# Spreads issued by ScalarE, B's rows loaded on a slot's release, relu shared: three edits in a conv, feed-forward and scan kernel

**Profile.** One profiled execution on the slowest core, in us unless ns is written; L12 is line 12 of the kernel. 1 busy time (PEld: TensorE's weight loads), 2 busy tenths in 40 slices (PEclk: granted clock), 3 DMA queues, 4 the chain that ended last, 5 costly groups with the idle time before them and its releaser, 6 DMA issues. The chain is left out here.

```text
span 9843.2 us, 158806 instructions
## 1 busy us (share of the span) xinstructions
PE 7560.3 (77%) x38534; PEld 4012.6 (41%) x38534; DVE 7685.6 (78%) x10627; ACT 5994.3 (61%) x9862; POOL 6224.4 (63%) x5957
## 2 busy tenths in 40 slices
PE   7999999999565777777777777777777777777665
PEld 5777777777342232332323233232222223222244
DVE  4555555564895888888888888888888888888898
ACT  3544444444564666666666666666666666666465
POOL 0111111110784888888888888888888888888787
PEclk9999999999766888888888888888888888888666
DMA  2120221210322444444444444444444444444322
GB/s 40 33 39 14 38 39 27 38 26 13 92 93 76 130 126 134 124 137 129 130 134 126 135 124 136 131 128 135 127 135 125 134 133 127 136 125 133 97 92 89
DMA packets 759906, 979.87 MB, mean 100 GB/s; under 512 B 295737, under 2 KB 394810, under 8 KB 759450
## 3 DMA queue, kind: packets, MB, share of 16 engines
q1 hardware_dynamic: 759450, 975.39, 35.2%
HBM read 664.61 MB, written 109.05 MB: 79 GB/s over the span
## 5 line engine op out<-in xcount | busy, mean ns | idle before, releaser
L1285 DVE TENSOR_TENSOR_SCAN mamba_state<-mamba_ps,mamba_carry,mamba_inflow 128x512 f32<-128x512 f32 x3072 | 3732.2, 1265 | 170.1 <-ACT mamba_ps L1425 166.5
L1576 POOL TENSOR_TENSOR mamba_state<-mamba_state,mamba_c_all 128x1536 f32<-128x1536 f32 x1024 | 3522.9, 3440 | 188.2 <-POOL mamba_carry L1571 188.2
L1425 ACT ACTIVATE mamba_ps<-mamba_spread,mamba_a_neg 128x512 f32 (+1 forms) x3072 | 1976.4, 682 | 841.9 <-DVE mamba_state L1285 724.3
L1665 PE MATMUL mamba_ps<-mamba_state,mamba_fold 128*64 128x512 f32 x6144 | 1676.4, 645 | 87.2 <-POOL mamba_state L1576 87.2
L482 POOL COPY conv_staged<-conv_wide 64x240 f32 x640 | 285.3, 446 | 2109.9 <-PE conv_ps L506 1712.1
L1555 POOL TENSOR_TENSOR mamba_inflow<-mamba_spread,mamba_b_all 128x512 f32<-128x512 f32 x1024 | 1301.9, 1271 | 197.2 <-DMA mamba_spread<-mamba_raw 197.2
L1269 DVE TENSOR_TENSOR mamba_inflow<-mamba_spread,mamba_ps 128x1024 f32<-128x1024 f32 x1024 | 1250.3, 1221 | 156.7 <-DVE mamba_state L1285 50.0
L1619 PE MATMUL mamba_ps<-mamba_u_t,mamba_w_taps 96*64 96x512 f32 x2304 | 873.8, 719 | 364.2 <-ACT mamba_u_t L1361 213.1
L408 ACT ACTIVATE conv_slope<-conv_ps,conv_coef 128x500 f32<-128x500 f32 x960 | 730.2, 767 | 574.1 <-PE conv_ps L515 527.4
L283 DVE TENSOR_TENSOR conv_poly<-conv_ps,conv_slope 128x500 f32<-128x500 f32 x960 | 647.4, 678 | 537.2 <-ACT conv_slope L408 535.4
L1665 PEld LDWEIGHTS mamba_ps<-mamba_state,mamba_fold 128*64 128x64 f32 x6144 | 488.2, 145 | 1169.2 <-issue 918.4
(11 more groups left out here) (127 smaller groups left out, 10941.0 us busy)
## 6 DMA issues: line engine op xcount, KB each, us to landing
mamba_b_all<-bc_rows SPq DMA_DIRECT2D x2048, 128.0 KB, 2.8
mamba_c_all<-bc_rows SPq DMA_DIRECT2D x2048, 128.0 KB, 2.9
mamba_spread<-mamba_raw SPq DMA_DIRECT2D x768, 256.0 KB, 4.0
mlp_tok<-x SPq DMA_DIRECT2D x256, 192.0 KB, 2.4
conv_raw<-in_x SPq DMA_DIRECT2D x16, 1536.0 KB, 16.0
conv_image<-in_x SPq DMA_DIRECT2D x32, 768.0 KB, 9.0
x<-conv_image SPq DMA_DIRECT2D x32, 768.0 KB, 7.4
x<-mlp_tok SPq DMA_DIRECT2D x128, 192.0 KB, 1.9
```

The costliest lines, as they stand in the source:

```text
L1285: v.tensor_tensor_scan(state[:, i % STATES, j, :], ps[:, DECAY_BANK + j, :], inflow[:, i % 2, j, :], start, ALU.mult, ALU.add).then_inc(st ...
L1425: ins = s_.activation(ps[:, DECAY_BANK + j, :], spread_of(n, i % 2, 0)[:, j, :], ACT.Exp, scale=a_neg[:, j, i // 2:i // 2 + 1])
L1576: g_.tensor_tensor(state[:, i % STATES, :, :], state[:, i % STATES, :, :], c_all[:, i % C_SLOTS, :].unsqueeze(1).to_broadcast([128, JB, T] ...
L1665: ins = t.matmul(ps[64 * b:64 * b + 64, j, :], fold[:], state[:, (pair * 2 + b) % STATES, j, :], start=False, stop=pair == N // 2 - 1)
```

**Timings so far.**

| what | value |
|---|---|
| median of 3 runs | 9825.99 us (9824.95 to 9838.23) |
| profiled execution, its span | 9845.37 us, 9843.2 us |
| busy: TensorE, VectorE, ScalarE, GpSimd | 7560.3, 7685.6, 5994.3, 6224.4 us |
| 3400 to 9200 us (scan layer): VectorE, ScalarE, GpSimd busy of 5800 | 5037.72, 3934.01, 4781.13 us |
| 9400 to 9843 us (last feed-forward): VectorE, ScalarE, GpSimd busy of 443 | 398.31, 267.67, 357.93 us |
| granted TensorE clock: scan layer, last feed-forward | 0.87, 0.69 |
| spread of delta and dx, 768 issues by SyncE's queue | 256 KB each, 4.0 us to landing |

**Task.**

```python
def _qlinear(x, W, b):
    y = q_acc(jnp.einsum('bsk,nk->bsn', q_mul(x), q_mul(W)))
    return q_acc(y + q_mul(b))
...
h = jax.nn.relu(_qlinear(x, W1, b1))
y = _qlinear(h, W2, b2)
...
delta = jax.nn.softplus(jnp.einsum('blr,dr->bld', dt, W_dt) + b_dt)
A = -jnp.exp(A_log)
dA = jnp.exp(delta[..., None] * A)
dBu = delta[..., None] * Bm[:, :, None, :] * xc[..., None]
def step(h, inp):
    dA_t, dBu_t, C_t = inp
    h = dA_t * h + dBu_t
    y = jnp.einsum('bdn,bn->bd', h, C_t)
    return (h, y)
```

**Modification.** In the scan layer the issue of the spreads moves from SyncE (steps 10 to 12) to ScalarE (steps 11 to 13, four issues a step, ahead of the step's delta copy and decays). B's rows are loaded once both readers of their slot are done, ahead of the wait for the product with C. The first block's "back" operation moves from step 9 to step 8, the load of tokens from step 15 to step 9. In the feed-forward the third block's relu runs on ScalarE, r_16 has two slots, and the result goes to a tile of its own with four slots, so that a load doesn't wait for a store. The edit touches no line of the convolution.

```diff
@@ -636,6 +637,7 @@
 
         ps = ctx.enter_context(nc.psum_tensor(f"{name}_ps", [128, 8, BANK], F32))
         tok = sb("tok", [128, U, PER, C])
+        result = sb("result", [128, R_SLOTS, PER, C])
...
@@ -715,7 +723,8 @@
             def store(q, k):
                 g, s = q * U + k, k % U
                 sp.wait_ge(result_ready, g + 1 + SEED)
-                sp.dma_start(out_g[bass.ds(g, 1)].rearrange("g p i c -> (g p) i c"), tok[:, s, :, :]).then_inc(stored[s % 2], 16)
+                sp.dma_start(out_g[bass.ds(g, 1)].rearrange("g p i c -> (g p) i c"), result[:, s % R_SLOTS, :, :]
+                             ).then_inc(stored[s % R_SLOTS], 16)
...
@@ -724,22 +733,20 @@
             def body(q, k):
 
                 store(q, k)
-                sp.wait_ge(stored[(k - 1) % 2], (q * (U // 2) + (k + 1) // 2) * 16)
-                load(q, k + U - 1)
-
+                load(q, k + U)
...
@@ -780,11 +787,12 @@
                 g, s = q * U + k, k % U
                 dve.wait_ge(h16_ready, (g + 1) * HB)
                 dve.wait_ge(hq_ready, g + SEED)
-                for j in range(HB):
-                    own.mark(v.tensor_scalar(r_16[:, j, :], h_16[:, s % 2, j, :], b1_q[:, j:j + 1], 0.0, ALU.add, ALU.max))
+                for j in range(HB - 1):
+                    own.mark(v.tensor_scalar(r_16[:, s % 2, j, :], h_16[:, s % 2, j, :], b1_q[:, j:j + 1], 0.0, ALU.add, ALU.max))
                 own.wait()
                 dve.wait_ge(o16_ready, g + 1)
-                v.tensor_copy(h_q[:, s % 2, :, :], r_16[:], saturate=False).then_inc(hq_ready, 1)
+                dve.wait_ge(r16_ready, g + 1)
+                v.tensor_copy(h_q[:, s % 2, :, :], r_16[:, s % 2, :, :], saturate=False).then_inc(hq_ready, 1)
...
@@ -821,6 +829,13 @@
                 act.wait_ge(hidden_ready, g * HB + j + 1)
                 s_.copy(h_16[:, k % 2, j, :], ps[:, H_BANK + j, :]).then_inc(h16_ready, 1)
 
+            def relu(q, k):
+
+                g, j = q * U + k, HB - 1
+                act.wait_ge(h16_ready, (g + 1) * HB)
+                s_.activation(r_16[:, k % 2, j, :], h_16[:, k % 2, j, :], ACT.Relu, bias=b1_q[:, j:j + 1]
+                              ).then_inc(r16_ready, 1)
...
@@ -850,6 +866,8 @@
                     to_h16(q, k, 2)
                 if has(g, 2):
                     to_o16(q, k - 2)
+                if has(g, 0):
+                    relu(q, k)
...
@@ -876,8 +894,10 @@
                 pool.wait_ge(result_ready, g + 1)
                 nc.gpsimd.tensor_tensor(y_16[:, s % 2, :, :], o_16[:, s % 2, :, :],
                                         b2_q[:].unsqueeze(1).to_broadcast([128, PER, C]), ALU.add).then_inc(y16_ready, 1)
+                pool.wait_ge(stored[s % R_SLOTS], (q * (U // R_SLOTS) + k // R_SLOTS + 1) * 16)
+                settle(pool)
                 pool.wait_ge(y16_ready, g + 1 + SEED)
-                nc.gpsimd.tensor_tensor(tok[:, s, :, :], tok[:, s, :, :], y_16[:, s % 2, :, :],
+                nc.gpsimd.tensor_tensor(result[:, s % R_SLOTS, :, :], tok[:, s, :, :], y_16[:, s % 2, :, :],
                                         ALU.add).then_inc(result_ready, 1)
...
@@ -1169,15 +1189,6 @@
                     sp.dma_start(c_all[64 * q:64 * q + 64, i % C_SLOTS, :], row_of(m, i, 2 * N, q)
                                  ).then_inc(c_loaded[i % C_SLOTS], 16)
 
-            def spread_out(m, j):
-                sp.wait_ge(delta_ready, m * JB + j + 1)
-                sp.wait_ge(dx_ready, m * JB + j + 1)
-                for b in range(2):
-                    for q in range(2):
-                        sp.dma_start(spread[64 * q:64 * q + 64, bass.ds(m % 2, 1), b, :, j, :]
-                                     .rearrange("p s a t -> p (s a) t"),
-                                     raw[64 * b:64 * b + 64, :, j, :]).then_inc(spread_loaded[j], 16)
...
@@ -1186,17 +1197,25 @@
             for i in range(C_SLOTS):
                 load_b(0, i)
                 load_c(0, i)
-            for j in range(JB):
-                spread_out(0, j)
             sp.wait_ge(b_copied, 1)
             sp.wait_ge(inflow_2_ready, 1)
             load_b(0, C_SLOTS)
 
             def body(n, first, last):
                 for i in range(N):
+                    ahead = i + C_SLOTS + 1
                     if i == N - C_SLOTS - 1 and not last:
                         sp.wait_ge(bc_stored, (n + 2) * 16)
                         settle(sp)
+                    if ahead < N or not last:
+                        sp.wait_ge(inflow_2_ready, n * N + i + 2)
+                        settle(sp)
+                        sp.wait_ge(b_copied, n * N + i + 2)
+                        settle(sp)
+                        if ahead < N:
+                            load_b(n, ahead)
+                        else:
+                            load_b(n + 1, ahead - N)
...
@@ -1204,17 +1223,11 @@
                         load_c(n, i + C_SLOTS)
                     elif not last:
                         load_c(n + 1, i + C_SLOTS - N)
-                    if i < N - C_SLOTS - 1:
-                        load_b(n, i + C_SLOTS + 1)
-                    elif not last:
-                        load_b(n + 1, i + C_SLOTS + 1 - N)
                     if i == 5 and not last:
                         store_bc(n + 1)
-                    if i in (10, 11, 12) and not last:
-                        spread_out(n + 1, i - 10)
                     if i == 7 and not first:
                         store(n - 1)
-                    if i == 15 and not first and not (isinstance(n, int) and n + SLOTS - 1 >= COUNT):
+                    if i == 9 and not first and not (isinstance(n, int) and n + SLOTS - 1 >= COUNT):
                         sp.wait_ge(stored, n * 32)
                         sp.wait_ge(tokens_loaded, (n + SLOTS - 1) * 32)
                         load(n + SLOTS - 1)
...
@@ -1407,6 +1420,15 @@
                 act.wait_ge(delta_summed, m * JB + j + 1)
                 s_.copy(pos[:, j, :], ps[:, BANK_7, :]).then_inc(delta_ready, 1)
 
+            def spread_out(m, j):
+                act.wait_ge(delta_ready, m * JB + j + 1)
+                act.wait_ge(dx_ready, m * JB + j + 1)
+                for b in range(2):
+                    for q in range(2):
+                        act.dma_start(spread[64 * q:64 * q + 64, bass.ds(m % 2, 1), b, :, j, :]
+                                      .rearrange("p s a t -> p (s a) t"),
+                                      raw[64 * b:64 * b + 64, :, j, :]).then_inc(spread_loaded[j], 16)
...
@@ -1477,6 +1501,8 @@
                             to_log(n + 1, BLOCKS_1_2, 2)
                     if i == 5 and not last:
                         silu_of_gate(n + 1)
+                    if i in (11, 12, 13) and not last:
+                        spread_out(n + 1, i - 11)
                     if i in (10, 11, 12) and not last:
                         to_delta(n + 1, i - 10)
...
@@ -1499,9 +1525,9 @@
                         if i == 7:
                             to_v(n + 1, 2)
                         if i == 8:
+                            to_back(n + 1, BLOCK_0, 1)
                             to_e(n + 1, BLOCKS_1_2, 2)
                         if i == 9:
-                            to_back(n + 1, BLOCK_0, 1)
                             to_back(n + 1, BLOCKS_1_2, 2)
...
```

More of the change, by code:

```diff
@@ L624, in quantized_mlp @@
     U = 8
+    R_SLOTS = 4
     SEED = 2
@@ L650, in quantized_mlp @@
         h_16 = sb("h_16", [128, 2, HB, GROUP], F16)
-        r_16 = sb("r_16", [128, HB, GROUP], F16)
+        r_16 = sb("r_16", [128, 2, HB, GROUP], F16)
         h_q = sb("h_q", [128, 2, HB, GROUP], E5M2)
@@ L670, in quantized_mlp @@
         loaded = [sem(f"tokens{s}_loaded") for s in range(U)]
-        stored = [sem("even_stored"), sem("odd_stored")]
+        stored = [sem(f"result{s}_stored") for s in range(R_SLOTS)]
         stats_ready = sem("stats_ready")
@@ L680, in quantized_mlp @@
         h16_ready = sem("h16_ready")
+        r16_ready = sem("r16_ready")
         hq_ready = sem("hq_ready")
@@ L685, in quantized_mlp @@
         result_ready = sem("result_ready")
+        settled = sem("settled")
         dve_own = sem("dve_own")
@@ L698, in over_steps, with settle @@
                 step(0, g, g)
+        def settle(eng):
+            eng.sem_inc(settled, 1)
         def has(g, lag):
@@ L726, in body @@
                 store(q, k)
-                sp.wait_ge(stored[(k - 1) % 2], (q * (U // 2) + (k + 1) // 2) * 16)
-                load(q, k + U - 1)
+                load(q, k + U)
+            for s in range(R_SLOTS):
+                sp.sem_inc(stored[s], 16)
             before()
-            store(0, 0)
             last = GROUPS - U
@@ L734, in _ @@
             with sp.Fori(0, turns) as q:
-                for k in range(1, U + 1):
+                for k in range(U):
                     body(q, k)
-            for k in range(1, 1 + last % U):
-                body(turns, k)
-            for g in range(last + 1, GROUPS):
```

(8 more changed lines are left out.)

**Forecast.** The prediction took VectorE to bound the scan layer and the feed-forward layers, with GpSimd limiting the latter's gain. It summed 9826 - 205 (scan layer) - 100 (feed-forwards) to 9520 us, range 9330 to 9700.

**Effect.** About level: a run takes 0.46% less time than it did.

The kernel takes 9788.83 us (9773.31 to 9791.88, 5 runs) against 9827.63 us before: ratio 0.9954, 95% interval 0.9939 to 0.9969. That is 39 us less, where some 306 were forecast. Single runs of one kernel differ by up to 24 us (before: 9820.25 to 9843.85 in a series of 13), so a difference of under some 20 us between the medians of two series says little.

| stretch | before | after | difference |
|---|---|---|---|
| start to the first dx (convolution, first feed-forward, start of the scan layer) | 3123.0 | 3096.1 | -26.9 us |
| first dx to the scan layer's last result | 6150.9 | 6153.3 | +2.4 us |
| last result to the end (last feed-forward) | 569.3 | 540.6 | -28.7 us |

The account below looks back on a forecast made before the run.

Parts of the forecast that it names:

- 205 us: Scan layer: 3.2 us a chunk remain as gain, 64 x 3.2 = 205 us.
- The wait of 5.4 us ahead of the first dx vanishes: Scan layer: VectorE's wait ahead of the first dx, 5.7 us a chunk, should vanish with the earlier back operation.
- The spreads' late landing costs 1.56 us a chunk: Scan layer: spreads leaving SyncE land late and cost VectorE 1.56 us at the next chunk's first step.
- Issuing a spread holds ScalarE's queue as long as SyncE's, about 3.4 us for four: Scan layer: if ScalarE's queue is held like SyncE's, steps 11 to 13 grow by 3.4 us each.
- this costs VectorE 5.9 us of waits in steps 11 to 14: Scan layer: following decay and delta, issuing on ScalarE gives waits of about 1.7, 2.6 and 1.6 us.
- B's earlier rows and the moved token load cure a wait of 0.70 us: Scan layer: loading B's rows and the tokens earlier removes a wait of 0.70 us.
- Together about 8 to 9 us of waits a chunk go: Scan layer: waits ahead of dx, for late spreads and for loads together, about 8 to 9 us a chunk, go.
- 3.2 remain as gain: Scan layer: after the waits caused by issuing on ScalarE, 3.2 us a chunk remain as gain.
- The other two cases: Scan layer: issue nearly free on ScalarE, 9180 us; issue of 1.6 us rather than 0.84, near 9900 us.
- The feed-forwards' 100 us: Feed-forward layers: one relu (0.38 us) and the statistics' wait (0.31 us) leave VectorE, 256 x 0.4 = 100 us.
- The limit set by GpSimd, 3.85 us a group: Feed-forward layers: GpSimd, 81% busy, stops the gain near 3.85 us a group, from 4.27 us.

**Why the prediction was right or wrong.**

It was right that the kernel gets faster, and wrong in size: 9788.83 us against 9520 forecast, which is 39 us less where 306 were expected. The scan layer was to give 205 us and gave nothing (6150.9 us before, 6153.3 after, in the traces). The main cause: loading tokens and rows of B earlier, booked as a small gain, made the scan layer some 100 us slower, for it gave back waits ahead of a chain through TensorE that nobody had counted, and lengthened that chain. One by one:

- **The wait of 5.4 us ahead of the first dx vanishes with the back operation in step 8: right.** With that one line alone the kernel took 9615.68 us against 9826.47, 211 us less, the largest effect of the whole change. It didn't give the full 5.7 us a chunk but 3.5: the first of delta's three sums now runs early, TensorE idles 4.5 us until the first dx, and its second sum takes 6.60 instead of 3.71 us (the first two matmuls 2.04 instead of 1.10), so 3.0 us of waits a chunk stay ahead of the second and third dx.
- **The spreads' late landing costs 1.56 us a chunk, which their issue by ScalarE cures: the wait went, but not by this.** The back operation's earlier place alone took ScalarE's wait for spreads from 105.2 to 18.8 us, so the move had next to nothing left to gain and only its price to pay.
- **Issuing a spread holds ScalarE's queue as long as SyncE's, about 3.4 us for four: right. That this costs VectorE 5.9 us of waits in steps 11 to 14: near as a sum by luck, and too high as a price.** Four issues took 3.59 us on ScalarE's queue, and the waits in one chunk were 2.18, 2.09 and 0.91 us where 1.7, 2.6 and 1.6 had been worked out. But with the issues back on SyncE and all else kept, 1.97 and 0.76 us of them were still there, from delta's slow sum, and the kernel was 129 us faster (9659.55 us): the issues cost 2.0 us a chunk. The Trainium skill, "DMA: Bandwidth & Descriptors", section "Issuing engines are not separate DMA queues", calls the sequencer's time for initiating a DMA usually small relative to the DMA itself; here it was 0.9 us an issue against 4.5 us to landing, and it lay in front of work that another engine waited for.
- **"B's earlier rows and the moved token load cure a wait of 0.70 us": wrong in sign, and the term that cost most.** Booked at 64 x 0.70 = 45 us of gain, the two loads cost the scan layer 79 us (tokens) and, on top, 21 us (B's rows) in the traces. Either load alone brings the stall that does it: with the spreads issued by SyncE and B's rows late the waits ahead of the scans were 4.8 us a chunk, with only the tokens late in the kernel after the stall ahead of step 7 was 3.90 us; with the back operation alone, and neither load, all waits ahead of the scans were 1.9 us a chunk.
- **"Together about 8 to 9 us of waits a chunk go", of which 3.2 remain as gain: wrong, and this is the step that failed.** It took every other wait as staying what it was, and left one path out: behind step 4, ScalarE's silu, then on TensorE the products dbc (which gives dt, B and C), skip (xc times D), fold (adds up the products of the states with C) and v (the first product for delta), and again ScalarE, must end before the decays of step 7. In the kernel before VectorE arrived there only 0.5 us early, because it had waited 1.9 us for the results on the way. With rows of B and tokens loaded early this wait of 1.9 us disappeared (112.5 us in the profile), and the chain itself grew by 1.46 us, since TensorE now idled 3.80 instead of 1.74 us ahead of dbc and ran it at the lower clock (granted 0.72 in that stretch, 1.00 before). The stall ahead of step 7 went from 0.5 to 3.9 us: 1.9 us of that only moved there, 1.46 us a chunk or 93 us in 64 chunks are a loss. That the clock is part of it is shown by four filler matmuls in that idle time, which made the kernel 117 us faster (9671.62 us) and cut the stall to 2.33 us. That the chain is what VectorE waits for shows where v alone was moved ahead of skip and fold: the stall ahead of step 7 was gone, though another of 5.6 us then stood ahead of step 8, and the kernel took 9975.72 us. Why the early loads let TensorE idle longer is read from the timelines (ScalarE no longer waits for B's row in step 3) and not shown by a run.
- **The sum itself doesn't come out.** 5.7 + 1.56 + 0.70 are 7.96 us, and less 5.9 they leave 2.1 us a chunk or 132 us, not 3.2 and 205. The rest of the 205 us is made up so, in the scan layer's stretch of the traces: the back operation with the spreads' wait, 7.26 us a chunk or 465 us forecast, gave 215; the issues, 378 us forecast, cost 118, as most of the waits that were put down to them are what the back operation leaves; these two misses nearly cancel, by luck. The loads missed by 45 + 100 us and the sum by 73. The other two cases were off as well: an issue of 1.6 us would add 4 x 0.76 us in three steps of 64 chunks, 584 us, which is about 10100 and not 9900 us; and issues that cost ScalarE nothing couldn't have given 9180 us, as without them on ScalarE the kernel still took 9659.55 us.
- **The feed-forwards' 100 us: half.** They gave 27 and 29 us in the traces. One relu less was to be worth its 0.38 us a group and the gone wait 0.31; with the relu back on VectorE the kernel took 9813.16 us, 24 us slower (0.1 us a group) than with it on ScalarE and 13 us faster than the kernel before. The term that was mis-sized is the relu's duration, taken as fixed: 430 ns before, 555 with three relus and no wait, 719 with two. In the timeline the relus run beside GpSimd's adds and end just behind them. The Trainium skill, "SBUF — State Buffer", section "Who interferes with whom", says that VectorE in its two-port modes, which casts and tensor_scalars can enter, and GpSimd share a port pair that one of them holds for the whole instruction; by that rule the time freed on VectorE would be spent at the lock until GpSimd's adds are through, and the trace agrees (two relus from 9604.74 to 9606.42, GpSimd's adds from 9604.36 to 9606.27). The lock itself was not isolated by a run.
- The limit set by GpSimd, 3.85 us a group, was not reached: a group takes 4.07 us, and GpSimd still idled 0.36 us of it ahead of its first add, mostly for ScalarE's eviction. No run tests this limit.

By the times of the runs the change is: -211 us for the back operation, about -55 for the feed-forwards, about +83 for the tokens' early load, +16 for B's rows, +129 for the spreads on ScalarE, together -38 us; measured -39. These are steps from one kernel to the next, so their sum must come out and proves nothing, and the shares of the two loads depend on the order in which they are taken.

**What to carry to other kernels.**

Work out for each wait that a change removes by how much the next chain misses its deadline, and count the waits that hide it: a wait upstream is worth only the distance to the next thing that ends as late. Ask also what TensorE does in the time that falls free, for a product behind a longer idle time can take half as long again, and a few useless matmuls there can be worth something: four gave 117 us here, eight cost 41. A DMA issue belongs on a queue that nobody waits for: 0.9 us an issue is more than an activation of 512 columns (0.68 us). Ask whether one part of a change already cures what another is for, as the back operation did with the late spreads. And when a change has several parts, time each part alone, since here one line was worth 211 us and the rest took back 172.

**What the runs showed of the hardware.**

- TensorE's matmuls at two speeds, by what went before: dbc 2.79 us behind 1.74 us of idle time and 4.25 us behind 3.80 us; delta's first two matmuls 1.10 us behind 1.67 us and 2.04 to 2.07 us behind 4.5 to 4.9 us. Filling the idle time of 3.8 us with four matmuls brought the mean of dbc's matmuls from 878 to 601 ns and the kernel down by 117 us.
- Four DMA issues of 256 KB each held ScalarE's queue for 3.59 us; behind three issues that took 2.76 us ScalarE's next copy waited 2.32 us.
- VectorE's relu of 128x512 in float16 took 430, 555 or 719 ns on the mean in three kernels; in the last, timelines show it beside GpSimd's adds. On ScalarE the same relu took 747 ns.
